# Squares by channel group, row sums in bf16 parts and a reciprocal bank by bank, in a two-layer local-similarity kernel

## The chip, the cores and the metric

The kernel runs on the 8 cores of one Trainium2 chip. Each core works on its own part of the data and none waits for another. The metric is the device time in microseconds (us) of the slowest core. The engines of a core are TensorE (PE in the profile, its weight loads PEld), VectorE (DVE), ScalarE (ACT), GpSimd (POOL) and SyncE (SP), which only issues transfers here. Each runs its own instructions in order; between engines, semaphores hold them.

## The reference

The input x is 2 images of 256 x 256 pixels with 384 channels, f32. Two equal layers follow each other:

```python
# _gn: normalise over (rows, columns, 12 channels) in 32 groups, no scale or shift
# box_sum(v, axis, w): sliding sum of width w, zero padded
s = box_sum(box_sum(x, 1, 1), 2, 5)                 # over 5 pixels of a row
num = box_sum(s * s, 3, 20)                         # over 20 channels
d = box_sum(box_sum(box_sum(x * x, 1, 1), 2, 5), 3, 20)
denum = d * norm[None, :, :, None]                  # norm: how many pixels the 5 cover
return jnp.nan_to_num(num / denum, nan=1.0)

x = x + layer(_gn(x))      # layer 0
x = x + layer(_gn(x))      # layer 1
```

## The kernel before

A core takes one image and a slab of 132 channels (11 groups of 12): 128 of them in the input of layer 0, 120 of its output; layer 1 reads 120 and gives 108. The partitions hold the pixels of half an image row. A tile is 16 image rows (32 segments of 132 channels); there are 16 tiles and 8 buffers for them (slots). A block is 4 image rows, 8 segments, so a layer has 64 blocks; q counts blocks over both layers (0 to 63 and 64 to 127), and a visit is the work on one tile, 4 blocks.

First all tiles are loaded once and VectorE measures their group statistics. Then each layer runs over its blocks, tile by tile, and for each block q does this:

- **Squares.** GpSimd subtracts the group mean (`centre`, `centred`, line 287), ScalarE squares the result in two instructions of 512 elements (`squares`, 354).
- **t.** TensorE sums the squares over 5 pixels of a row, with the square as weights and a band matrix moving, f32 (`squares_summed`, 515). The output is transposed: channels on the partitions.
- **Three parts of t.** ScalarE takes t in bf16 (`top`, 364), VectorE the rest (`mid`, 733), GpSimd what the upper half of mid leaves (`low`, 306).
- **den.** TensorE sums the three parts over 20 channels: 24 bf16 matmuls (`den_summed`, 559).
- **s and num.** TensorE sums the raw rows over 5 pixels, f32 (`rows_summed`, 539), ScalarE scales, shifts and squares (`take_s`, `sT`, 372), and TensorE sums over channels, f32 (`num_summed`, 576).
- **Ratio.** ScalarE guesses 1/den by a logarithm (413) and an exponential (419). VectorE improves the guess with two products (`approach`, 689, and `refine`, 698), and multiplies by num (`weigh`, 711). GpSimd adds the ratio to the rows in place (`add_ratio`, 298).

The order is written out by hand. In the round of block q each engine does: TensorE t(q+1), den(q), s(q+1), num(q); ScalarE top(q+1), log and exponential of q, squares(q+2), sT(q+1); VectorE mid(q+1), the two products of q, weigh(q); GpSimd low(q+1), centre(q+3), add(q). In layer 0 VectorE has more: the outermost two channels are put right (718, 723), and in between it measures the statistics of the tile that the last visit gave, for layer 1 (613). Each of t, s, den and num has one PSUM buffer of two banks, so that t(q+1) waits for mid(q), den(q+1) for the second product of q, s(q+1) for sT(q), num(q+1) for weigh(q). SyncE stores the tiles that are replaced and fetches the next into their slots.

The outermost statements of the round on GpSimd and VectorE are quoted here; the functions stand below.

```python
for q in range(start, end):        # gpsimd
    if q + 1 < end:
        cut_low(q + 1)
    if q + 3 < end:
        centre(q + 3)
    add_ratio(q)
```

## Time and profile before

| | |
|---|---|
| time, median of 3 runs | 999.77 us (999.09 to 1000.07) |
| the profiled execution | 998.74 us, its span on the slowest core 996.9 us |
| spans of the 8 cores | 995.4 to 996.9 us |
| granted TensorE clock, mean | 0.996 to 0.997 of full |
| busy: TensorE, GpSimd, VectorE, ScalarE | 870.1, 799.3, 781.2, 704.9 us |
| f32 sums of s, t and num on TensorE (lines 539, 515, 576) | 256.1, 250.8, 249.5 us, 2048 instructions each |
| centring on GpSimd (line 287) | 294.6 us, 130 instructions |
| a tile fetched in the layers (2112 KB) | 9.7 us to landing from the first layer's output |

The loading and measuring takes the first 118 us or so. Layer 0 then runs to about 560 us, and layer 1 from about 570 us to the end. A row of the profile gives an instruction or a few merged ones: start, length, engine, source line, operation, what is written and read with the shapes, and in brackets how long the engine stood idle before it and who released it. Buffer numbers are left out of names; `shared` is the buffer of the guess and ratio, `sT` the squared s. An f32 matmul appears as two instructions. A row of busy times by stretch has the stretch, its length, the busy us and instructions of PE, PEld, DVE, ACT and POOL, the granted clock, the DMA share and GB/s.

### The profile page before, as it was taken

The page shows a single profiled execution, that of the slowest core. Times are in us where ns is not written, and L with a number is a line of the kernel's source. Part 1 is how long each engine was busy: PE and PEld are TensorE (multiplying, and loading weights), DVE is VectorE, ACT ScalarE, POOL GpSimd, SP SyncE. Part 2 cuts the span into 40 slices and gives each one's busy share as a digit, 9 for nine tenths or more (in the row PEclk, how much of TensorE's full clock was granted, in tenths as well). Part 3 has the DMA queues.
Part 4 walks back from the last instruction along what each step waited for, and adds up shares of the span by engine and source line. Part 5 has one row for each costly group of instructions (what it writes and reads, how often), then busy time and mean ns, then how long its engine had stood idle before and what let it go on. Part 6 is the DMA issues. An engine that isn't in the chain of part 4 may idle for free.

```text
span 996.9 us, 22512 instructions; the slowest of 8 cores (995.4 to 996.9 us)
## 1 busy us (share of the span) xinstructions
PE 870.1 (87%) x9266; PEld 855.2 (86%) x9266; DVE 781.2 (78%) x1083; ACT 704.9 (71%) x1177; POOL 799.3 (80%) x394
## 2 busy tenths in 40 slices
PE   0000499999999999999999899999999999999997
PEld 0000289999999999999999599999999999999997
DVE  4889768999999999999999867666667666676666
ACT  0000188888888888888887288888888888888885
POOL 0000179999999999999998499999999999999996
PEclk9999999999999999999999999999999999999999
DMA  9999302444444442000000004444434442211114
GB/s 290 344 338 338 107 2 88 145 144 146 153 149 164 162 164 88 2 2 2 2 2 2 1 2 176 173 176 151 162 144 179 156 173 88 88 70 70 71 66 164
DMA packets 9462, 123.27 MB, mean 124 GB/s; under 512 B 1168, under 2 KB 1424, under 8 KB 2192
## 3 DMA queue, kind: packets, MB, share of 16 engines
q1 hardware_dynamic: 9360, 121.82, 34.3%
q8 instruction: 74, 1.21, 0.5%
q14 instruction: 28, 0.23, 0.1%
HBM read 69.92 MB, written 51.90 MB: 122 GB/s over the span
## 4 chain that ended last, share of the span: by engine, by line
PE 79%; DVE 9%; DMA 8%; SPq 2%; ACT 1%; issue 1%; another core or an unknown queue 0%; POOL 0%; POOLq 0%; ACTq 0%; DVEq 0%
PE s_ps L539 21%; PE t_ps L515 21%; PE num_ps L576 21%; PE den_ps L559 14%; DMA tile<-x_dram 5%; DMA band_c<-bands_c_dram 4%; DVE stats L613 2%; DVE den_ps L689 1%; DVE shared L698 1%; DVE shared L711 1%; DVE mid L733 1%; PE t_ps L469 1%; PE num_ps L462 1%; SPq L241 1%; SPq L239 1%
## 5 line engine op out<-in xcount | busy, mean ns | idle before, releaser
L287 POOL TENSOR_TENSOR centred<-tile,mean_row 128x1024 f32<-128x1024 f32 (+3 forms) x130 | 294.6, 2268 | 125.1 <-DVE mean_row L649 125.1
L298 POOL TENSOR_TENSOR tile<-tile,shared 128x960 f32<-128x960 f32 (+1 forms) x129 | 272.1, 2110 | 32.5 <-DVE shared L711 32.5
L306 POOL TENSOR_TENSOR low<-mid 128x1024 bf16<-128x1024 f32 (+3 forms) x131 | 242.7, 1854 | 37.2 <-DVE mid L733 37.1
L539 PE MATMUL s_ps<-band_w,tile 128*128 128x130 f32 (+1 forms) x2048 | 256.1, 278 | 0.0
L515 PE MATMUL t_ps<-band_w,square 128*128 128x130 f32 (+1 forms) x2048 | 250.8, 275 | 1.6 <-DVE mid L733 1.6
L576 PE MATMUL num_ps<-band_c,sT 128*128 128x120 f32 (+1 forms) x2048 | 249.5, 275 | 0.0
L364 ACT ACTIVATE top<-t_ps,rvar_col 128x512 bf16<-128x512 f32 (+1 forms) x256 | 175.6, 687 | 96.3 <-PE t_ps L515 78.5
L576 PEld LDWEIGHTS num_ps<-band_c,sT 128*128 128x128 f32 (+1 forms) x2048 | 240.1, 193 | 0.1
L515 PEld LDWEIGHTS t_ps<-band_w,square 128*128 128x128 f32 (+1 forms) x2048 | 237.6, 187 | 2.7 <-DVE mid L733 1.8
L539 PEld LDWEIGHTS s_ps<-band_w,tile 128*128 128x128 f32 (+1 forms) x2048 | 237.2, 187 | 0.0
L733 DVE SCALAR_TENSOR_TENSOR mid<-t_ps,rvar_col,top 128x1024 f32<-128x1024 f32 (+3 forms) x131 | 164.7, 1258 | 92.5 <-ACT top L364 90.6
L613 DVE BATCH_NORM_STATS2 stats<-tile 128x6 f32<-128x384 f32 (+3 forms) x357 | 166.7, 522 | 24.6 <-DMA tile<-x_dram 24.6
L689 DVE SCALAR_TENSOR_TENSOR den_ps<-den_ps,shared 128x960 f32<-128x960 f32 (+1 forms) x129 | 143.1, 1109 | 52.6 <-ACT shared L419 51.3
L413 ACT ACTIVATE shared<-den_ps 128x480 f32<-128x480 f32 (+1 forms) x254 | 131.6, 549 | 56.4 <-DVE den_ps L718 56.4
L559 PE MATMUL den_ps<-band_b,top 128*128 128x120 bf16 (+1 forms) x1024 | 161.9, 214 | 3.5 <-DVE shared L698 2.9
L559 PE MATMUL den_ps<-band_b,low 128*128 128x120 bf16 (+1 forms) x1024 | 161.9, 214 | 0.0
L559 PE MATMUL den_ps<-band_b,mid 128*128 128x120 bf16 (+1 forms) x1024 | 161.7, 214 | 0.0
L372 ACT ACTIVATE sT<-s_ps,less_col,rstd_col 128x1024 f32<-128x1024 f32 (+1 forms) x128 | 153.4, 1199 | 0.4 <-PE s_ps L539 0.4
L711 DVE SCALAR_TENSOR_TENSOR shared<-num_ps,shared 128x960 f32<-128x960 f32 (+1 forms) x129 | 141.8, 1100 | 9.5 <-DVE num_ps L723 0.8
L698 DVE SCALAR_TENSOR_TENSOR shared<-den_ps,shared 128x960 f32<-128x960 f32 (+1 forms) x129 | 141.8, 1100 | 4.3
L354 ACT ACTIVATE square<-centred 128x512 f32<-128x512 f32 (+1 forms) x256 | 143.1, 610 | 2.2 <-POOL centred L287 2.2
L419 ACT ACTIVATE shared<-shared 128x480 f32<-128x480 f32 (+1 forms) x254 | 133.6, 580 | 0.0
(59 smaller groups left out, 393.0 us busy)
## 6 DMA issues: line engine op xcount, KB each, us to landing
tile<-x_dram SPq DMA_DIRECT2D x23, 2112.0 KB, 29.4
out_dram<-tile SPq DMA_DIRECT2D x15, 2112.0 KB, 7.1
first_layer_out<-tile SPq DMA_DIRECT2D x8, 2112.0 KB, 15.5
tile<-first_layer_out SPq DMA_DIRECT2D x8, 2112.0 KB, 9.7
tile<-x_dram SPq DMA_DIRECT2D x2, 1056.0 KB, 44.9
out_dram<-tile SPq DMA_DIRECT2D x3, 528.0 KB, 3.2
out_dram<-tile SPq DMA_DIRECT2D x2, 264.0 KB, 2.1
band_w<-bands_w_dram SPq DMA_DIRECT2D x1, 512.0 KB, 43.8
```

The lines of the kernel that those rows point to most:

```text
L287: nc.gpsimd.tensor_tensor(centred[q % 2][:, segs, 0:n], rows[:, segs, 0:n], mean_row[:, 0:n].unsqueeze(1).to_broadcast([P, count, n]), ALU ...
L298: nc.gpsimd.tensor_tensor(rows[:, segs, 0:n], rows[:, segs, 0:n], ratio[:, segs, :], ALU.subtract).then_inc(rows_out, 1)
L306: nc.gpsimd.tensor_tensor(low[q % 2][0:n, bank], mid[q % 2][0:n, bank], top_half(mid[q % 2][0:n, :])[:, bank], ALU.subtract).then_inc(low_ ...
L364: nc.scalar.activation(top[q % 2][0:n, bank], t_ps[0:n, bank], ACT.Copy, scale=rvar_col[0:n, :]).then_inc(t_taken, 1)
L372: nc.scalar.activation(sT[q % 2][0:n, :], s_ps[0:n, :], ACT.Square, bias=less_col[0:n, :], scale=rstd_col[0:n, :]).then_inc(s_taken, 1)
L515: last = nc.tensor.matmul(t_ps[0:n, into:into + WN], square[q % 2][:, (2 * b + r) * HALVES + j, 0:n], band_w[:, 1, j, at:at + WN], start=( ...
L539: last = nc.tensor.matmul(s_ps[0:n, into:into + WN], rows[:, (2 * b + r) * HALVES + j, 0:n], band_w[:, 0, j, at:at + WN], start=(r == 0 an ...
L559: last = nc.tensor.matmul(den_ps[:, b * BANK + s * m:b * BANK + (s + 1) * m], part, band_b[0:n, at:at + m], start=(s == 0 and i == 0), sto ...
L576: last = nc.tensor.matmul(num_ps[:, b * BANK + s * m:b * BANK + (s + 1) * m], sT[q % 2][0:n, pixels], band_c[0:n, at:at + m], start=(s == ...
L613: last = nc.vector.bn_stats(stats[:, k, column * 6:(column + 1) * 6], tile[:, :, CG * k:CG * (k + 1)])
L689: nc.vector.scalar_tensor_tensor(sums, sums, TINY, guess, ALU.add, ALU.mult).then_inc(near_done, 1)
L733: nc.vector.scalar_tensor_tensor(mid[q % 2][0:n, bank], t_ps[0:n, bank], rvar_col[0:n, :], top[q % 2][0:n, bank], ALU.mult, ALU.subtract). ...
```

## The change

Four things change.

1. **Squares.** Only the first two visits of a layer are centred on GpSimd as before (into the square buffer, which ScalarE then squares in place). For the later visits ScalarE squares (mean - x) straight from the tile, 12 channels at a time over all 32 segments, with the mean as its bias: 11 instructions a tile in layer 0 and 10 in layer 1, 2 or 3 of them in a round (`tile_squares`). The square buffers hold a whole tile each.
2. **s in three bf16 parts.** In the odd blocks of layer 0 from 11 on and in all of layer 1 from 67 on, s is summed from the upper half words of the rows, the upper half words of what is left (`rows_mid`) and the rest (`rows_low`), with a bf16 band: 24 bf16 matmuls in place of 8 f32 ones. GpSimd makes rows_mid in layer 0, VectorE in layer 1; rows_low is GpSimd's in both.
3. **Reciprocal.** In layer 1 the two products are made bank by bank, and den of the next block waits bank by bank.
4. **Slots.** 7 tile buffers in place of 8, so 9 tiles of a layer are replaced, not 8.

```diff
-SLOTS = 8
+SLOTS = 7
+CENTRED_VISITS = 2
...
+def top_half_rows(rows):
+
+    return rows.bitcast(BF16).rearrange("p s (c two) -> p s c two", two=2)[:, :, :, 1]
...
-        centred = [sb(f"centred{i}", [P, BSEG, P]) for i in range(2)]
-        square = [sb(f"square{i}", [P, BSEG, P]) for i in range(2)]
+        square = [sb(f"square{i}", [P, SEGS, P]) for i in range(2)]
+        rows_mid = [sb(f"rows_mid{i}", [P, BSEG, P]) for i in range(2)]
+        rows_low = [sb(f"rows_low{i}", [P, BSEG, P], BF16) for i in range(2)]
...
+        def wait_squared(engine, q, b):
+
+            visit, e = divmod(q, BLOCKS)
+            layer, v = divmod(visit, TILES)
+            if v < CENTRED_VISITS:
+                engine.wait_ge(rows_squared, 2 * (layer * CENTRED_VISITS * BLOCKS + v * BLOCKS + e) + b + 1)
+            else:
+                engine.wait_ge(tile_squared, sum(square_groups(u // TILES) for u in range(visit + 1)
+                                                 if u % TILES >= CENTRED_VISITS))
+
+        def squares_of(q, layer):
+
+            visit, e = divmod(q + 1, BLOCKS)
+            target = visit + 1
+            if visit // TILES != layer or target // TILES != layer or target % TILES < CENTRED_VISITS:
+                return target, range(0)
+            n = square_groups(layer)
+            return target, range(n * e // BLOCKS, n * (e + 1) // BLOCKS)
+        def in_thirds(q):
+
+            if q < NBLOCK:
+                return q % 2 == 1 and q >= CENTRED_VISITS * BLOCKS + 2
+            return q >= NBLOCK + 3
+
+        def thirds_until(q):
+            return sum(in_thirds(p) for p in range(q + 1))
+
+        split_blocks = [q for q in range(LAYERS * NBLOCK) if in_thirds(q)]
...
+                    if layer == 1:
+                        pool.wait_ge(t_summed, 2 * NBLOCK)
                     n = IN[layer]
                     for part in pieces(q, FIRST):
                         segs = slice(part.start * PSEG, part.stop * PSEG)
                         count = segs.stop - segs.start
-                        nc.gpsimd.tensor_tensor(centred[q % 2][:, segs, 0:n], rows[:, segs, 0:n],
+                        into = square[visit % 2][:, e * BSEG + segs.start:e * BSEG + segs.stop, 0:n]
+                        nc.gpsimd.tensor_tensor(into, rows[:, segs, 0:n],
                                                 mean_row[:, 0:n].unsqueeze(1).to_broadcast([P, count, n]),
                                                 ALU.subtract).then_inc(rows_centred, 1)
+
+                def cut_rows_mid(q):
+                    visit, e = divmod(q, BLOCKS)
+                    k = thirds_until(q) - 1
+                    rows = place(q)[1][:, :, 0:P]
+                    if visit % TILES >= SLOTS:
+                        pool.wait_ge(*fetched(visit))
+                    if k >= 2:
+                        pool.wait_ge(s_summed, split_blocks[k - 2] + 1)
+                    nc.gpsimd.tensor_tensor(rows_mid[k % 2][:], rows, top_half_rows(rows), ALU.subtract
+                                            ).then_inc(rows_mid_cut, 1)
+
+                def cut_rows_low(q):
+                    k = thirds_until(q) - 1
+                    pool.wait_ge(rows_mid_cut, k + 1)
+                    n = IN[q // NBLOCK]
+                    mid_rows = rows_mid[k % 2][:, :, 0:n]
+                    nc.gpsimd.tensor_tensor(rows_low[k % 2][:, :, 0:n], mid_rows, top_half_rows(mid_rows), ALU.subtract
+                                            ).then_inc(rows_low_cut, 1)
...
-                        if q + 3 < end:
+                        if q + 3 < start + CENTRED_VISITS * BLOCKS:
                             centre(q + 3)
+                        if layer == 0 and q + 3 < end and in_thirds(q + 3):
+                            cut_rows_mid(q + 3)
+                        if q + 2 < end and in_thirds(q + 2):
+                            cut_rows_low(q + 2)
...
+                        act.wait_ge(rows_centred, centred_half(q, b))
+                        part = square[visit % 2][:, e * BSEG + b * PSEG:e * BSEG + (b + 1) * PSEG, 0:n]
+                        nc.scalar.activation(part, part, ACT.Square).then_inc(rows_squared, 1)
+
+                def tile_squares(q):
+                    layer = q // NBLOCK
+                    visit, groups = squares_of(q, layer)
+                    if len(groups):
+                        if visit % TILES >= SLOTS:
+                            act.wait_ge(*fetched(visit))
+                        act.wait_ge(t_summed, 2 * BLOCKS * (visit - 1))
+                        rows = tiles[tile_of(visit) % SLOTS]
+                        for k in groups:
+                            c = slice(CG * k, min(CG * (k + 1), IN[layer]))
+                            nc.scalar.activation(square[visit % 2][:, :, c], rows[:, :, c], ACT.Square, scale=-1.0,
+                                                 bias=mean_row[:, CG * k:CG * k + 1]).then_inc(tile_squared, 1)
...
-                        if q + 2 < end:
+                        if q + 2 < start + CENTRED_VISITS * BLOCKS:
                             squares(q + 2)
+                        tile_squares(q)
...
+                    if in_thirds(q):
+                        pe.wait_ge(constants_set, 2)
+                        pe.wait_ge(rows_low_cut, thirds_until(q))
...
-                                last = nc.tensor.matmul(s_ps[0:n, into:into + WN],
-                                                        rows[:, (2 * b + r) * HALVES + j, 0:n],
-                                                        band_w[:, 0, j, at:at + WN], start=(r == 0 and j == 0),
-                                                        stop=(r == 1 and j == HALVES - 1), skip_group_check=True)
+                                seg = (2 * b + r) * HALVES + j
+                                if in_thirds(q):
+                                    k, band = (thirds_until(q) - 1) % 2, band_wb[:, j, at:at + WN]
+                                    parts = (top_half_rows(rows[:, :, 0:P])[:, seg],
+                                             top_half_rows(rows_mid[k][:])[:, seg], rows_low[k][:, seg, :])
+                                else:
+                                    parts, band = (rows[:, seg, 0:n],), band_w[:, 0, j, at:at + WN]
+                                height = P if in_thirds(q) else n
+                                for i, part in enumerate(parts):
+                                    last = nc.tensor.matmul(s_ps[0:height, into:into + WN], part, band,
+                                                            start=(r == 0 and j == 0 and i == 0),
+                                                            stop=(r == 1 and j == HALVES - 1 and i == len(parts) - 1),
+                                                            skip_group_check=True)
...
-                    else:
-                        pe.wait_ge(refined, q)
                     for b in range(2):
+                        if q > 0:
+                            pe.wait_ge(refined, counted_half(q - 1, SPLIT, b))
...
+                def cut_rows_mid(q):
+                    visit, e = divmod(q, BLOCKS)
+                    k = thirds_until(q) - 1
+                    rows = place(q)[1][:, :, 0:IN[1]]
+                    if visit % TILES >= SLOTS:
+                        dve.wait_ge(*fetched(visit))
+                    if k >= 2:
+                        dve.wait_ge(s_summed, split_blocks[k - 2] + 1)
+                    nc.vector.tensor_tensor(rows_mid[k % 2][:, :, 0:IN[1]], rows, top_half_rows(rows), ALU.subtract
+                                            ).then_inc(rows_mid_cut, 1)
...
+                        nc.vector.tensor_copy(band_wb[:], band_w[:, 0, :, :]).then_inc(constants_set, 1)
...
-                        approach(q)
-                        refine(q)
+                        for part in pieces(q, SPLIT):
+                            approach(q, part)
+                            refine(q, part)
                         if layer == 0:
                             whole_num(q)
                         weigh(q)
+                        if layer == 1 and q + 3 < end and in_thirds(q + 3):
+                            cut_rows_mid(q + 3)
```

The order of instructions changes at three places that matter below. On GpSimd in the middle of layer 0, before (two rounds: low is the third part of t, `centred` the centring, `tile` the add):

```order
L306 TENSOR_TENSOR low<-mid 128x1024
L287 TENSOR_TENSOR centred<-tile,mean_row 128x1024
L298 TENSOR_TENSOR tile<-tile,shared 128x8x120
L306 TENSOR_TENSOR low<-mid 128x1024
L287 TENSOR_TENSOR centred<-tile,mean_row 128x1024
L298 TENSOR_TENSOR tile<-tile,shared 128x8x120
```

and now, two rounds from block 8 on:

```order
L387 TENSOR_TENSOR low<-mid 128x1024
L361 TENSOR_TENSOR rows_mid<-tile 128x1024
L379 TENSOR_TENSOR tile<-tile,shared 128x8x120
L387 TENSOR_TENSOR low<-mid 128x1024
L369 TENSOR_TENSOR rows_low<-rows_mid 128x1024
L379 TENSOR_TENSOR tile<-tile,shared 128x8x120
```

The centring is gone, and rows_mid and rows_low stand in its place in turn.

On GpSimd near the start of layer 1, before, every round is this:

```order
L306 TENSOR_TENSOR low<-mid 120x1024
L287 TENSOR_TENSOR centred<-tile,mean_row 128x8x120
L298 TENSOR_TENSOR tile<-tile,shared 128x8x108
L306 TENSOR_TENSOR low<-mid 120x1024
L287 TENSOR_TENSOR centred<-tile,mean_row 128x8x120
L298 TENSOR_TENSOR tile<-tile,shared 128x8x108
```

and now, the rounds of q = 68, 69 and 70 (`square<-tile,mean_row` is the centring):

```order
L387 TENSOR_TENSOR low<-mid 120x1024
L349 TENSOR_TENSOR square<-tile,mean_row 128x8x120
L369 TENSOR_TENSOR rows_low<-rows_mid 128x8x120
L379 TENSOR_TENSOR tile<-tile,shared 128x8x108
L387 TENSOR_TENSOR low<-mid 120x1024
L369 TENSOR_TENSOR rows_low<-rows_mid 128x8x120
L379 TENSOR_TENSOR tile<-tile,shared 128x8x108
L387 TENSOR_TENSOR low<-mid 120x1024
L369 TENSOR_TENSOR rows_low<-rows_mid 128x8x120
```

In the rounds of 65 to 68 GpSimd has four instructions, later three.

On VectorE in layer 1, before (mid, the two products, the product with num):

```order
L733 SCALAR_TENSOR_TENSOR mid<-t_ps,rvar_col,top 120x1024
L689 SCALAR_TENSOR_TENSOR den_ps<-den_ps,shared 128x2x432
L698 SCALAR_TENSOR_TENSOR shared<-den_ps,shared 128x864
L711 SCALAR_TENSOR_TENSOR shared<-num_ps,shared 128x864
L733 SCALAR_TENSOR_TENSOR mid<-t_ps,rvar_col,top 120x1024
```

and now:

```order
L841 SCALAR_TENSOR_TENSOR mid<-t_ps,rvar_col,top 120x1024
L798 SCALAR_TENSOR_TENSOR den_ps<-den_ps,shared 128x432
L806 SCALAR_TENSOR_TENSOR shared<-den_ps,shared 128x432
L798 SCALAR_TENSOR_TENSOR den_ps<-den_ps,shared 128x432
L806 SCALAR_TENSOR_TENSOR shared<-den_ps,shared 128x432
L819 SCALAR_TENSOR_TENSOR shared<-num_ps,shared 128x864
L853 TENSOR_TENSOR rows_mid<-tile 128x8x120
L841 SCALAR_TENSOR_TENSOR mid<-t_ps,rvar_col,top 120x1024
```

The two products stand in halves, and rows_mid stands between the product with num and the next mid.

## Rows read from the trace of the kernel before

**Rows 1.** The page: busy tenths in 40 slices of the span.

```profile
PE   0000499999999999999999899999999999999997
...
DVE  4889768999999999999999867666667666676666
...
POOL 0000179999999999999998499999999999999996
```

**Rows 2.** Busy us of PE, PEld, DVE, ACT, POOL: ten blocks of each layer.

```profile
400.00:466.79 66.79, 66.79 (x723) 66.67 (x722) 60.35 (x85) 55.20 (x91) 64.11 (x31) 1.00 0.01 1
...
700.00:765.30 65.30, 65.30 (x722) 65.16 (x721) 44.66 (x41) 53.41 (x90) 60.61 (x31) 1.00 0.40 151
```

**Rows 3.** In order of time, one block of layer 0: start, us, what.

```profile
303.06 1.16 DVE L698 SCALAR_TENSOR_TENSOR shared<-den_ps,shared 128x960 f32<-128x960 f32 x1
...
304.81 0.22 PE L559 MATMUL den_ps<-band_b,top 128*128 128x120 bf16 x1
...
306.02 0.22 PE L559 MATMUL den_ps<-band_b,low 128*128 128x120 bf16 x1
...
306.07 2.01 PE L539 MATMUL s_ps<-band_w,tile 128*128 128x130 f32 x16
...
307.92 0.27 PE L576 MATMUL num_ps<-band_c,sT 128*128 128x120 f32 x1
```

**Rows 4.** In order of time, one block of layer 1.

```profile
805.71 0.21 PE L559 MATMUL den_ps<-band_b,top 120*128 120x108 bf16 x1
...
806.80 0.21 PE L559 MATMUL den_ps<-band_b,low 120*128 120x108 bf16 x1
...
806.85 1.99 PE L539 MATMUL s_ps<-band_w,tile 128*120 128x130 f32 x16
...
808.08 1.89 POOL L306 TENSOR_TENSOR low<-mid 120x1024 bf16<-120x1024 f32 x1 [0.48 <-DVE mid L733]
...
808.52 1.06 DVE L689 SCALAR_TENSOR_TENSOR den_ps<-den_ps,shared 128x864 f32<-128x864 f32 x1 [0.52 <-ACT shared L419]
...
808.68 1.93 PE L576 MATMUL num_ps<-band_c,sT 120*128 120x108 f32 x16
...
809.93 2.23 POOL L287 TENSOR_TENSOR centred<-tile,mean_row 128x960 f32<-128x960 f32 x1
...
812.12 2.02 POOL L298 TENSOR_TENSOR tile<-tile,shared 128x864 f32<-128x864 f32 x1
...
813.24 1.28 DVE L733 SCALAR_TENSOR_TENSOR mid<-t_ps,rvar_col,top 120x1024 f32<-120x1024 f32 x1 [1.41 <-ACT top L364]
```

**Rows 5.** Groups by line and form: VectorE in the whole span, ScalarE from 300 to 500.

```profile
L689 DVE SCALAR_TENSOR_TENSOR den_ps<-den_ps,shared 128x432 f32<-128x432 f32 x2 | 1.2, 616 | 1.2 <-ACT shared L401 1.2
...
L354 ACT ACTIVATE square<-centred 128x512 f32<-128x512 f32 x60 | 34.4, 628 | 0.0
```

**Rows 6.** In order of time, VectorE and GpSimd at the two starts and ends of layers.

```profile
119.06 4.82 POOL L287 TENSOR_TENSOR centred<-tile,mean_row 128x512 f32<-128x512 f32 x3 [118.62 <-DVE mean_row L649]
...
120.81 0.78 DVE L634 TENSOR_SCALAR extra_scale<-share_col,rstd_row 128x2 f32<-128x2 f32 x1
...
121.51 2.40 DVE L635 TENSOR_SCALAR extra_scale<-share_col,mean_row,rstd_row 128x3 f32<-128x3 f32 x1
...
131.02 0.68 DVE L681 TENSOR_TENSOR extra_addnum<-shared,extra_addnum 128x512 f32<-128x512 f32 x1
...
546.17 2.22 POOL L298 TENSOR_TENSOR tile<-tile,shared 128x960 f32<-128x960 f32 x1 [2.57 <-DVE shared L711]
546.99 1.43 DVE L627 COPY stats<-lane_mv 128x11 f32<-128x11 f32 x1
...
548.33 0.17 DVE L628 TENSOR_SCALAR stats<-lane_mv 128x11 f32<-128x11 f32 x1
```

**Rows 7.** In order of time, TensorE at the end of layer 0.

```profile
553.20 0.23 PE L559 MATMUL den_ps<-band_b,top 128*128 128x120 bf16 x1 [2.93 <-DVE shared L698]
...
554.62 3.48 PE L576 MATMUL num_ps<-band_c,sT 128*128 128x120 f32 x16
```

87 lines of the change are left out of this document (48 added, 39 removed).

## The prediction

> **What bounds the kernel now.** I read the page first, then the busy times of two stretches, then one block of each layer in order of time, and last the rows in which VectorE and GpSimd meet. The profiled execution took 998.74 us, 1.84 around its span of 996.9 and 1.03 under the median of 999.77; sums below are made against 998.74 and 1.0 is added at the end. The page shows TensorE at nine tenths in both layers, VectorE at nine in layer 0 and six in layer 1, GpSimd at nine in both [rows 1]. The stretches make it exact [rows 2]: in ten blocks of layer 0 (66.79 us) TensorE is busy for all of it, GpSimd for 64.11, VectorE 60.35, ScalarE 55.20; in ten blocks of layer 1 (65.30) TensorE again for all, GpSimd 60.61, ScalarE 53.41, VectorE 44.66. So a block costs 6.68 and 6.53 us, both TensorE's. GpSimd leaves 0.27 and 0.47 us of a block free.
>
> **TensorE's saving.** An f32 s sum holds TensorE from 306.07 to 307.92, 1.85 us [rows 3], in layer 1 from 806.85 to 808.68, 1.83 us [rows 4]. The new form is 24 bf16 matmuls of 130 columns. den is 24 of the same kind: in layer 0 (120 columns) the first starts at 304.81 and the last at 306.02, so 52.6 ns each over 23 steps; in layer 1 (108 columns) 805.71 to 806.80, 47.4 ns. That is 0.43 ns a column, so 130 columns give 56.9 ns and 24 give 1.37 us. den's middle part already reads every second half word as weights, at this pace. A changed block saves 0.48 us in layer 0 and 0.46 in layer 1. Blocks changed: in layer 0 the odd ones from 11 to 63, 27; in layer 1 those from 67 to 127, 61. If TensorE alone counted: 27 x 0.48 = 13.0 and 61 x 0.46 = 28.1, 41 us.
>
> **Layer 0, what the other engines allow.** GpSimd loses the centring (4.82 us for two blocks [rows 6]) and gets rows_mid in one block, rows_low in the next. rows_low is like low, 1.9 us [rows 4]; rows_mid has low's inputs and the centring's output, so between 1.9 and 2.4. With low and the add it is busy for at most as long as before. VectorE has 6.04 us of work a block on average; blocks of TensorE now alternate between 6.68 and 6.20, mean 6.44. The tightest chain is den, logs, powers, the two products, next den: the second product starts at 303.06 and lasts 1.16, and the next den starts at 304.81, 0.59 later, more than the 0.48 that a block is shortened by [rows 3]. Near the layer's end VectorE also joins statistics, and I leave 1 us for that. ScalarE squares a tile in 11 instructions of up to 384 elements; 512 elements took 628 ns [rows 5]. Below zero there is nothing to bound: 384 elements cost no more than 512, so 11 x 0.63 / 4 = 1.73 us a block at most, against 34.4 / 30 = 1.15 now; ScalarE idles 1.16 us a block [rows 2], which hides the 0.6. Without that cover it would cost 0.6 x 112 blocks = 67 us. In layer 1 it is 10 instructions, 10 x 0.63 / 4 = 1.58 against some 1.1, so at most 5.34 + 0.48 = 5.82 us of work in a block of 6.07. Layer 0: 13.0 - 1 = **12 us gained**. Seven slots, not eight: one tile more is stored and fetched again. A later tile has some 16 blocks, about 100 us, between its request and its first use, so nothing; in the opening six or seven requests are still outstanding, nothing. band_wb's copy falls where VectorE waits for the first top anyway.
>
> **Layer 1, GpSimd and VectorE.** VectorE waits 1.41 us ahead of mid [rows 4]. There the change puts rows_mid, 960 elements with both inputs in SBUF. The one such VectorE row of size, 512 elements at 131.02, took 0.68 us with GpSimd idle [rows 6]. A further element costs about 1.03 ns (864 elements take 1.06 us [rows 4], 432 take 0.616 [rows 5], so 0.44 for 432), and 448 more give 1.15 us; from start to start I count 1.1. Each product by bank costs 2 x 0.616 in place of 1.06, 0.17 more, of which neighbours that overlap by some 0.1 give back half. VectorE: 4.47 now [rows 2] + 1.1 + 0.15 = 5.7 us of work, under 6.07.
>
> The question is whether it can run beside GpSimd. The trace has three rows that speak to it [rows 6]. Two tensor_scalars of 2 and 3 elements took 0.78 and 2.40 us while GpSimd centred; they ended about when its second and third piece did (119.06 + 4.82 = 123.88; the third began near 121.5). A copy of 11 elements took 1.43 us, from 546.99 to 548.42, beside a GpSimd add that ended at 548.39; the tensor_scalar right behind it took 0.17. So some VectorE instructions stand until GpSimd's running instruction is over, and get in between two of its instructions that follow at once. Those three have one input each. Every large VectorE instruction of the loop has at most one input in SBUF and none is stretched. No row has two SBUF inputs beside a busy GpSimd. From below the price is nothing (it then lasts what it lasts alone), from above a full exclusion. I take exclusion, as the rows that show the two engines meeting on SBUF at all show just that.
>
> The Trainium skill, "SBUF — State Buffer", section "Who interferes with whom", says that a VectorE instruction with two SBUF inputs contends with a GpSimd instruction that reads SBUF, and that one of them blocks fully until the other ends. The trace shows the blocking, in the three rows named, but not for this kind of instruction. By that rule the sum is the forecast's; if it did not hold here, the sum would be rival (a)'s.
>
> With exclusion GpSimd's block is its own work plus the hold. Work now: 6.06; less the centring (809.93 to 812.12, 2.19 [rows 4]); plus rows_low with 960 elements, low's 1.89 x 960/1024 = 1.77 (2.19 if it runs at the centring's pace): 5.64. Plus 1.1 for the hold: **6.74 us a block**, 0.21 more than now, and over TensorE's 6.07. Does VectorE get in without a further round? It ends its third product, asks for rows_mid, and GpSimd is at the end of rows_low or waits for that very product; then comes mid (1.28) while GpSimd adds (2.02), and low finds mid ready. VectorE has 6.74 - 5.7 = 1.0 us for waiting. So GpSimd's sum sets the pace.
>
> The first two visits of layer 1 still centre on GpSimd. In four blocks (those of q = 65 to 68) it has low, the centring, rows_low and the add: 6.74 + 2.19 = 8.93, 2.40 over now, 9.6 in all. Its slack ahead of den is 2.3 (low starts at 808.08, takes 1.90, the next den starts 6.53 after 805.71, at 812.24 [rows 4]): 7.3 us lost. TensorE's gaps are near 2.9 us there. After a gap of 2.93 at 553.20 a num sum took 3.48 us [rows 7] in place of 1.93 [rows 4], nearly what 1.2 GHz in place of 2.4 would give; while GpSimd sets the pace I price that at nothing.
>
> Sum of layer 1: 7.3 for the centring blocks, 56 x 0.21 = 11.8 for the rest, about 2 for hand-overs (an estimate, 60 x 0.03), less 3 x 0.46 = 1.4 for the last three blocks, which have no hold: 19.7 us lost. Against 12 gained that is 998.74 + 7.7 = 1006.4, and with the 1.0 to the median **1007 us**. The range of this case: a hold of 1.0 and full layer 0 gain give 1000; rows_low at the centring's pace adds 60 x 0.42 = 25, to 1032, which is far from the row of its like (low, with a bf16 input and output); I take 1000 to 1022.
>
> **Rivals.**
> (a) No exclusion for two inputs. Then TensorE sets 6.07 us in layer 1: 28.1 less the four centring blocks (4 x (7.83 - 6.53) = 5.2, less the slack 2.3, and their saving of 1.9) about 5, is 23 gained, with 12 of layer 0: 998.74 - 35 + 1 = 965. For it: the unstretched loop instructions. Against: the three rows. Range 958 to 972.
> (b) The hold falls mostly into time that GpSimd waits, or the two share by element. Layer 1 then stays near TensorE's or the present pace: 6.53 less 0 to 0.2, so 990 (980 to 998). Against: with 5.64 of work and a hold, GpSimd has no wait left over.
> (c) VectorE loses the race: the add goes first (2.02), then rows_mid 1.1, then mid 1.28 with GpSimd idle. A block is then 6.74 + 1.28 = 8.0 and the time 998.74 - 12 + 7 + 56 x 1.5 = 1078. Against: the tensor_scalar that got in between two pieces.
> (d) The squares by tile bind ScalarE. Its cover in layer 0 is 1.15 + 1.16 less the 0.24 by which blocks shorten, 2.07 us a block, so they pass it above 2.07 / 2.75 = 0.75 us each. At 0.80 that is 0.13 a block over 52 blocks, 7 us more than the forecast, 1014. Against: 512 elements took 0.63.
>
> **Chances.** The forecast with its own range 0.53, of which 0.03 lies under the time before by more than 0.2% and 0.05 within it; (a) 0.27; (b) 0.12; (c) 0.05; (d) 0.03. The ends of the range: 960, which holds nearly all of (a), to 1024. A difference of 0.2% is what a measurement of this kernel can tell from none: three runs lie within 0.1%. Faster: 0.27 + 0.12 + 0.03 = 0.42. Same: 0.05. Slower: 0.45 + 0.05 + 0.03 = 0.53.
>
> **What would show it.** After: the s sum at about 1.37 us; layer 0 at 6.44 a block, layer 1 at 6.7. In layer 1 the mean of rows_mid on VectorE well over 1.15 us (it stands behind GpSimd), or GpSimd's instruction beside it longer, and TensorE idle before den on low. Wrong if rows_mid is 1.15 us with a GpSimd instruction running across it; then 965. Wrong also if TensorE waits in layer 0 on VectorE's products.

## The result and the profile after

The changed kernel took 1008.86 us in the median of 4 runs (1007.94 to 1009.19), the kernel before beside it 999.92. The ratio is 1.0089, with a 95% interval of 1.0072 to 1.0107: slower by 9 us. The forecast was 1007 us. Its sum came out nearly right, but two of its terms did not, and they cancel: it counted 12 us gained in layer 0, of which nothing came, and 14 us lost in the steady part of layer 1 (11.8 and 2 for hand-overs), where 1.2 us were gained.

The page of the changed kernel, busy tenths in 40 slices of a span of 1007.0 us, answers to [rows 1]:

```profile
PE   0000499999999999999999797999999999999997
...
DVE  4788868999999999999999777999999999999997
...
POOL 0000178788888988898888499999999999999998
```

VectorE is now as full in layer 1 as TensorE (before: six or seven tenths), GpSimd less full in layer 0. The chain that ended last tells who holds the end, by engine, before and after:

```profile
PE 79%; DVE 9%; DMA 8%; SPq 2%; ACT 1%; issue 1%; another core or an unknown queue 0%; POOL 0%; POOLq 0%; ACTq 0%; DVEq 0%
```

```profile
POOL 38%; PE 34%; DMA 9%; DVE 9%; ACT 7%; issue 2%; SPq 1%; POOLq 0%; ACTq 0%; DVEq 0%
```

Before, TensorE had 79% of that chain. GpSimd now has 38%, about one half of that; in layer 1 it is GpSimd that is never idle (next rows). The busy times in stretches of 66 us, layer 0 and layer 1, with the columns of [rows 2] (stretch, length, then PE, PEld, DVE, ACT and POOL):

```profile
400.00:466.00 66.00, 64.76 (x759) 64.32 (x759) 59.73 (x84) 57.22 (x98) 58.59 (x31) 1.00 0.10 35
...
700.00:766.00 66.00, 63.77 (x820) 62.34 (x819) 64.27 (x72) 57.08 (x97) 66.00 (x31) 1.00 0.49 190
```

In layer 1 GpSimd is busy for all 66.00 us, and TensorE no longer. In layer 0 no engine is: TensorE lacks 1.24 us, and GpSimd has over 7 us free. Something waits there on order, not on load.

**Where the 10 us of the profiled executions went** (span 996.9 to 1007.0). GpSimd's `low` starts once a block, so its starts count blocks on both traces. These rows, GpSimd in order of time, are the lows of blocks 0, 63, 64, 66, 70 and 126, first of the kernel before, then of the changed one:

```profile
126.61 2.04 POOL L306 TENSOR_TENSOR low<-mid 128x512 bf16<-128x512 f32 x2 [2.73 <-DVE mid L733]
...
549.98 1.89 POOL L306 TENSOR_TENSOR low<-mid 128x1024 bf16<-128x1024 f32 x1 [1.59 <-DVE mid L733]
...
574.48 2.04 POOL L306 TENSOR_TENSOR low<-mid 120x512 bf16<-120x512 f32 x2 [0.37 <-DVE mid L733]
...
586.09 1.89 POOL L306 TENSOR_TENSOR low<-mid 120x1024 bf16<-120x1024 f32 x1 [0.48 <-DVE mid L733]
...
612.21 1.89 POOL L306 TENSOR_TENSOR low<-mid 120x1024 bf16<-120x1024 f32 x1 [0.47 <-DVE mid L733]
...
977.82 1.89 POOL L306 TENSOR_TENSOR low<-mid 120x1024 bf16<-120x1024 f32 x1 [0.47 <-DVE mid L733]
```

```profile
127.63 2.04 POOL L387 TENSOR_TENSOR low<-mid 128x512 bf16<-128x512 f32 x2 [2.74 <-DVE mid L841]
...
552.35 1.89 POOL L387 TENSOR_TENSOR low<-mid 128x1024 bf16<-128x1024 f32 x1 [1.59 <-DVE mid L841]
...
578.11 2.04 POOL L387 TENSOR_TENSOR low<-mid 120x512 bf16<-120x512 f32 x2 [0.69 <-DVE mid L841]
...
591.31 1.89 POOL L387 TENSOR_TENSOR low<-mid 120x1024 bf16<-120x1024 f32 x1
...
626.05 1.89 POOL L387 TENSOR_TENSOR low<-mid 120x1024 bf16<-120x1024 f32 x1
...
990.49 1.90 POOL L387 TENSOR_TENSOR low<-mid 120x1024 bf16<-120x1024 f32 x1
```

| stretch | before, us | after, us | difference | forecast |
|---|---|---|---|---|
| to the first low | 126.61 | 127.63 | +1.0 | 0 |
| blocks 0 to 63 (layer 0) | 423.37 | 424.72 | +1.4 | -12 |
| crossing, 63 to 64 | 24.50 | 25.76 | +1.3 | 0 |
| 64 to 66 | 11.61 | 13.20 | +1.6 | 0 |
| 66 to 70 (centring on GpSimd and parts) | 26.12 | 34.74 | +8.6 | +7.3 |
| 70 to 126 | 365.61 | 364.44 | -1.2 | +11.8 and 2 |
| from there to the end of the span | 19.05 | 16.55 | -2.5 | -1.4 |

The two large misses stand in lines 2 and 6, with opposite signs. Both traces are of the slowest core. Line 3 is a little smaller in the mean of the 8 cores (24.97 and 25.76 us, so +0.8).

**Layer 1, steady.** The changed kernel in order of time, GpSimd and VectorE:

```profile
797.32 1.78 POOL L369 TENSOR_TENSOR rows_low<-rows_mid 128x960 bf16<-128x960 f32 x1
...
798.22 1.90 DVE L853 TENSOR_TENSOR rows_mid<-tile 128x960 f32<-128x960 f32 x1
...
799.07 2.94 POOL L379 TENSOR_TENSOR tile<-tile,shared 128x864 f32<-128x864 f32 x1
...
801.97 1.90 POOL L387 TENSOR_TENSOR low<-mid 120x1024 bf16<-120x1024 f32 x1
803.82 1.79 POOL L369 TENSOR_TENSOR rows_low<-rows_mid 128x960 bf16<-128x960 f32 x1
```

rows_mid is asked for at 798.22, while GpSimd is in rows_low. It ends at 800.12, 1.02 us after rows_low's end at 799.10. The add that starts then takes 2.94 us, where it took 2.02 before [rows 4]. So each stands for the other, as the forecast had it. That VectorE stands for GpSimd, the tensor_scalars of [rows 6] had shown. A block is 803.82 - 797.32 = 6.50 us, GpSimd's three instructions back to back.

**Layer 0.** The changed kernel, one block, in order of time: ScalarE's log, exponential and three squares by channel group, with TensorE's num beside them and its t behind them.

```profile
334.65 1.04 ACT L509 ACTIVATE shared<-den_ps 128x480 f32<-128x480 f32 x2 [0.79 <-DVE den_ps L826]
335.57 1.10 ACT L515 ACTIVATE shared<-shared 128x480 f32<-128x480 f32 x2
...
335.60 2.00 PE L686 MATMUL num_ps<-band_c,sT 128*128 128x120 f32 x16
...
336.56 1.51 ACT L450 ACTIVATE square<-tile,mean_row 128x384 f32<-128x384 f32 x3
...
338.21 2.02 PE L613 MATMUL t_ps<-band_w,square 128*128 128x130 f32 x16 [0.62 <-ACT square L450]
```

t starts 0.14 us after the last square of the tile has ended (338.07), so it is the squares that it waits for. That is once a visit, since the squares of the other blocks have been made with it. The lows of layer 0 come 6.27, 7.04, 6.71 and 6.69 us apart: one block is shorter by 0.41, and the other block that bf16 parts should shorten gives its saving and more back to the wait (7.04). Their sum of 26.71 is as long as four blocks were before (4 x 6.68 = 26.72).

### The profile page after: what moved, and what is told of

It is laid out like the page before. It is cut to its first block, busy times and chain, and to the rows that moved or that the text cites. A ratio compares the mean times of both kernels' runs of the same rounds, so it can differ in the third digit from the quotient of the medians.

```text
span 1007.0 us, 24382 instructions; the slowest of 8 cores (1003.7 to 1007.0 us)
## 1 busy us (share of the span) xinstructions
PE 849.9 (84%) x9970; PEld 825.4 (82%) x9970; DVE 894.3 (89%) x1271; ACT 733.9 (73%) x1247; POOL 807.4 (80%) x397
## 4 chain that ended last, share of the span: by engine, by line
POOL 38%; PE 34%; DMA 9%; DVE 9%; ACT 7%; issue 2%; SPq 1%; POOLq 0%; ACTq 0%; DVEq 0%
POOL tile L379 16%; POOL low L387 11%; PE t_ps L613 11%; POOL rows_low L369 10%; PE num_ps L686 8%; PE den_ps L669 7%; PE s_ps L649 7%; DMA tile<-x_dram 6%; DMA band_c<-bands_c_dram 3%; DVE stats L723 2%; ACT square L450 2%; ACT shared L509 2%; ACT shared L515 1%; DVE den_ps L798 1%; DVE shared L806 1%
## 5 line engine op out<-in xcount | busy, mean ns | idle before, releaser
L379 POOL TENSOR_TENSOR tile<-tile,shared 128x960 f32<-128x960 f32 (+1 forms) x129 | 325.7, 2525 | 55.5 <-DVE shared L819 55.5
L613 PE MATMUL t_ps<-band_w,square 128*128 128x130 f32 (+1 forms) x2048 | 253.2, 276 | 10.8 <-ACT square L450 9.0
L686 PE MATMUL num_ps<-band_c,sT 128*128 128x120 f32 (+1 forms) x2048 | 253.3, 277 | 0.0
L798 DVE SCALAR_TENSOR_TENSOR den_ps<-den_ps,shared 128x432 f32<-128x432 f32 (+1 forms) x192 | 151.9, 791 | 19.5 <-ACT shared L515 18.5
L369 POOL TENSOR_TENSOR rows_low<-rows_mid 128x960 bf16<-128x960 f32 (+1 forms) x88 | 162.8, 1850 | 0.0
L450 ACT ACTIVATE square<-tile,mean_row 128x384 f32<-128x384 f32 (+1 forms) x294 | 158.5, 603 | 0.0
L806 DVE SCALAR_TENSOR_TENSOR shared<-den_ps,shared 128x432 f32<-128x432 f32 (+1 forms) x192 | 151.9, 791 | 6.6
L649 PE MATMUL s_ps<-band_wb,tile 128*128 128x130 bf16 x704 | 126.4, 222 | 19.0 <-POOL rows_low L369 13.8
L349 POOL TENSOR_TENSOR square<-tile,mean_row 128x1024 f32<-128x1024 f32 (+3 forms) x18 | 36.9, 2059 | 126.1 <-DVE mean_row L759 126.1
```

The source lines that it names most:

```text
L369: nc.gpsimd.tensor_tensor(rows_low[k % 2][:, :, 0:n], mid_rows, top_half_rows(mid_rows), ALU.subtract).then_inc(rows_low_cut, 1)
L379: nc.gpsimd.tensor_tensor(rows[:, segs, 0:n], rows[:, segs, 0:n], ratio[:, segs, :], ALU.subtract).then_inc(rows_out, 1)
L450: nc.scalar.activation(square[visit % 2][:, :, c], rows[:, :, c], ACT.Square, scale=-1.0, bias=mean_row[:, CG * k:CG * k + 1]).then_inc(ti ...
L613: last = nc.tensor.matmul(t_ps[0:n, into:into + WN], square[visit % 2][:, e * BSEG + (2 * b + r) * HALVES + j, 0:n], band_w[:, 1, j, at:at ...
L649: last = nc.tensor.matmul(s_ps[0:height, into:into + WN], part, band, start=(r == 0 and j == 0 and i == 0), stop=(r == 1 and j == HALVES - ...
L686: last = nc.tensor.matmul(num_ps[:, b * BANK + s * m:b * BANK + (s + 1) * m], sT[q % 2][0:n, pixels], band_c[0:n, at:at + m], start=(s == ...
```

## Experiments

Times on other chips differ (the kernel before took 997.8 to 1000.3 us), so each run is given with the ratio to the kernel before on its own chip; the changed kernel stands at 1.0089. An expectation in us was made for the first chip.

**Squares a round earlier.** The wait in layer 0 was the first suspect.

```diff
-            visit, e = divmod(q + 1, BLOCKS)
+            visit, e = divmod(q + 2, BLOCKS)      # in squares_of
```

> The changed kernel with one edit: each tile's squares by channel group are made one round earlier (squares_of counts from q + 2 in place of q + 1). Theory: in layer 0 the bf16 parts do shorten two blocks of four by 0.48 us, but once a visit t waits some 0.9 us for the last squares of the tile; with the squares a round earlier that wait goes, 13 or 14 visits x 0.9 = 12 us, so 1008.9 - 12 = 997 us, and the blocks of layer 0 alternate near 6.2 and 6.68 us. Layer 1, which GpSimd paces, stays at 6.50. Rival: VectorE or the den chain holds layer 0 at 26.7 us a visit whatever the squares do; then the time stays within 2 us of 1008.9.

Measured: 995.53 us, ratio 0.9977 (0.9968 to 0.9987), 11 us under the changed kernel by ratio. The stretch of layer 0, with the columns of before:

```profile
400.00:466.00 66.00, 66.00 (x775) 65.87 (x773) 62.09 (x89) 58.10 (x101) 60.70 (x32) 1.00 0.01 4
```

TensorE is busy for all of it, and the lows come 6.27 and 6.66 us apart in turn (mean of 48 blocks 6.49, before 6.68). Blocks 0 to 63 take 413.9 us, 10.8 under the changed kernel. One changed index gives back most of what the forecast had counted for layer 0: against the kernel before it is 9.5 us, not 12. From block 54 on the lows come about 6.65 apart again, where VectorE's instructions, with the statistics among them, follow each other without a gap. The rival (VectorE or the den chain) falls for the blocks ahead of these: VectorE's work fits, at 62.09.

**Parts from block 71 on.** The start of layer 1.

```diff
-            return q >= NBLOCK + 3
+            return q >= NBLOCK + 7      # in in_thirds
```

> The changed kernel with one edit: in layer 1 the bf16 parts begin at block 71 in place of 67, after the last centring on GpSimd. Theory: the four blocks of 8.7 us at the start of layer 1 (low, centring, rows_low and add on GpSimd, and VectorE's rows_mid) go back to about 6.5, so 4 x 2.15 = 8.6 us less: 1000 us. Rival: these blocks are long because TensorE's clock falls at the start of the layer or because the layer starts late; then under 3 us change, 1006 or more.

Measured: 998.10 us, ratio 1.0003 (0.9993 to 1.0012), 8.6 us under the changed kernel by ratio. Its GpSimd in order of time, in the blocks that were long:

```profile
594.15 1.89 POOL L387 TENSOR_TENSOR low<-mid 120x1024 bf16<-120x1024 f32 x1 [0.47 <-DVE mid L841]
596.00 2.23 POOL L349 TENSOR_TENSOR square<-tile,mean_row 128x960 f32<-128x960 f32 x1
598.18 2.02 POOL L379 TENSOR_TENSOR tile<-tile,shared 128x864 f32<-128x864 f32 x1
600.68 1.89 POOL L387 TENSOR_TENSOR low<-mid 120x1024 bf16<-120x1024 f32 x1 [0.47 <-DVE mid L841]
```

6.53 us a block again, where the changed kernel has 8.68. Blocks 66 to 70 take 26.5 us in place of 34.7. So the four long blocks are GpSimd's fourth instruction and the hold, not the clock.

**The exclusion: two inputs in SBUF or one.** A pair with the same order. In both VectorE makes rows_mid ahead of the product with num; in the second, rows_mid's other input lies in PSUM. That kernel leaves the middle part of the rows out. The operation (minimum, not difference) and the type of the second input (f32, not bf16) change with it.

```diff
 # both
+                        if layer == 1 and q + 3 < end and in_thirds(q + 3):
+                            dve.wait_ge(num_done, q + 1)
+                            cut_rows_mid(q + 3)
                         weigh(q)
-                        if layer == 1 and q + 3 < end and in_thirds(q + 3):
-                            cut_rows_mid(q + 3)
 # the second alone, in cut_rows_mid (960 elements either way)
-                    nc.vector.tensor_tensor(rows_mid..., rows, top_half_rows(rows), ALU.subtract
+                    nc.vector.tensor_tensor(rows_mid..., rows, both_banks(num_ps, 0)..., ALU.min
```

> The changed kernel, but in layer 1 VectorE makes rows_mid ahead of its product with num, not behind it, with a wait for num. It is the partner of the next run and has the same order and both inputs in SBUF. Theory (VectorE with two SBUF inputs and GpSimd exclude each other): rows_mid still takes well over 1.1 us in the mean or some GpSimd instruction is lengthened by some 0.9, and layer 1's blocks are 6.5 us or more, since the add waits for the product behind it: 1009 to 1035 us. Rival (no exclusion, rows_mid only long in its old place): rows_mid 1.1 us, blocks near 6.07, 985 us.

> As the run before, but rows_mid's second input is num in PSUM and its operation min, so that one input is in SBUF; the elements are as many. It leaves the middle part of the rows out: rows_mid holds other numbers. Theory: with one SBUF input nothing is excluded, rows_mid takes 1.1 us, GpSimd's add 2.02, and layer 1's blocks from 71 on fall to TensorE's 6.07 (GpSimd's own sum is 5.6): 56 x 0.43 + 4 x 0.9 = 28 us less than the changed kernel, about 981 us. Rival (VectorE's extra work or its place sets the pace, not the port): no faster than the run with two SBUF inputs by more than 3 us.

Measured: 1008.10 us (1.0105; 1.0085 to 1.0125) with two inputs in SBUF, 985.03 us (0.9874; 0.9854 to 0.9894) with one. The first in order of time:

```profile
801.84 1.38 DVE L853 TENSOR_TENSOR rows_mid<-tile 128x960 f32<-128x960 f32 x1
...
800.31 1.89 POOL L387 TENSOR_TENSOR low<-mid 120x1024 bf16<-120x1024 f32 x1
802.16 2.70 POOL L369 TENSOR_TENSOR rows_low<-rows_mid 128x960 bf16<-128x960 f32 x1
804.83 2.04 POOL L379 TENSOR_TENSOR tile<-tile,shared 128x864 f32<-128x864 f32 x1
```

and the second:

```profile
800.99 1.14 DVE L853 TENSOR_TENSOR rows_mid<-tile,num_ps 128x960 f32<-128x960 f32 x1
...
799.05 1.90 POOL L387 TENSOR_TENSOR low<-mid 120x1024 bf16<-120x1024 f32 x1
800.91 1.79 POOL L369 TENSOR_TENSOR rows_low<-rows_mid 128x960 bf16<-128x960 f32 x1
803.18 2.03 POOL L379 TENSOR_TENSOR tile<-tile,shared 128x864 f32<-128x864 f32 x1 [0.48 <-DVE shared L819]
```

With two inputs in SBUF the hold has moved along with rows_mid: now rows_low is the long one, 2.70 us, and the add takes 2.04 again. The block is 6.51. With one input rows_mid takes 1.14 us and lies wholly beside rows_low, which is not longer than alone (1.79); the block falls to 6.16, TensorE is busy throughout, and GpSimd waits 0.48 us once more. That is what the forecast's rival (a) expected of layer 1, at 6.07 us a block. The second run was expected at 981 us; its ratio puts it at 987 on the first chip, 6 over, since TensorE's block is 6.16 and not 6.07. This pair is what shows the exclusion for an instruction with two SBUF inputs. The differences in operation and type were not tried by themselves; with two SBUF inputs rows_mid takes 1.15 us where it doesn't have to wait (the shortest ones of the changed kernel), so they hardly change its own length. The Trainium skill's rule that such an instruction contends with a GpSimd instruction that reads SBUF ("SBUF — State Buffer", section "Who interferes with whom") holds here as it is stated, at 0.91 us of GpSimd's time for 960 elements.

**No parts in layer 0, and none in layer 1.** Each takes one half of the change back.

```diff
 # first
-                return q % 2 == 1 and q >= CENTRED_VISITS * BLOCKS + 2
+                return False
 # second
-            return q >= NBLOCK + 3
+            return False
```

> The changed kernel without bf16 parts in layer 0 (its s sums all f32), two small buffers cleared at the start. Theory: in the changed kernel the two shortened blocks of a visit give back what they save in one wait of t for the tile's last squares; with f32 sums t is due 0.48 us later in that block, so the wait shrinks by as much and only the other block gets longer: 13 visits x 0.48 = 6 us over the changed kernel, which stands at about 1.009 of the kernel before, so about 1.015. Rival: the parts save in layer 0 all of their 13 us and something else lost it; then 1.022.

Measured: 1011.49 us, ratio 1.0111 (1.0096 to 1.0126). The lows come 6.68, 7.07, 6.71 and 6.68 us apart, so a visit has 27.14 us, 0.43 over the changed kernel's; blocks 11 to 63 take 354.4 us, 4.4 more. The whole is 2.2 us slower by ratio, where 6 were expected and 13 by the rival, though the two intervals overlap. Two things make up the gap to the 4.4: the crossing of the layers takes 25.0 us here and 25.8 with the parts, and blocks 64 to 66 take 11.9 in place of 13.2, because no core of this run shows the long t sum at the start of layer 1 (below). The long block is there with f32 sums too, and t's wait has shrunk (0.62 us with the parts):

```profile
339.97 2.02 PE L613 MATMUL t_ps<-band_w,square 128*128 128x130 f32 x16 [0.19 <-ACT square L450]
```

> The changed kernel without bf16 parts in layer 1 (its s sums all f32, no rows_mid on VectorE, no rows_low there). Theory: layer 1 goes back to TensorE's 6.53 us a block, 0.03 over the changed kernel's 6.50, and the four long blocks at its start go: 56 x 0.03 - 8.6 = 7 us less than the changed kernel, 1.002 of the kernel before. What is left over 1 is layer 0 (1), the crossing of the layers (1) and the opening. Rival: the parts save time in layer 1 beyond its start; then no less than the changed kernel's 1.009.

Measured: 1001.73 us, ratio 1.0037 (1.0022 to 1.0052), 5 us under the changed kernel (7 expected). Layer 1 has 6.53 us a block, and 66 to 70 are 26.2 us. From the low of block 126 to the end it takes 18.6 us, 2.0 more than with the parts, which the expectation had left out. So in layer 1 the parts bring 0.03 us a block and 2 us at the end, and cost 8.6 at the start.

**Whole products in layer 1.**

```diff
-        SPLIT = range(NBLOCK, 2 * NBLOCK)
+        SPLIT = LAST
```

> The changed kernel with the reciprocal's two products of layer 1 made whole, as before the change, but for the last block. Theory: GpSimd sets layer 1's pace and VectorE has room (5.7 of 6.5 us), so the bank by bank form neither costs nor saves: within 1.5 us of the changed kernel (1.009 of the kernel before). Rival: the halves are what lets VectorE reach rows_mid in time, and whole products make a block 0.1 to 0.3 us longer: 6 to 18 us slower.

Measured: 1009.68 us, ratio 1.0090 (1.0073 to 1.0107), the changed kernel's to a tenth of a per mille. The bank by bank form is neither help nor harm while GpSimd sets the pace: rows_mid just takes longer, 2.17 us in place of 1.90 in a steady block, since VectorE comes to it sooner.

**Seven slots.** The kernel before with seven tile buffers.

```diff
-SLOTS = 8
+SLOTS = 7      # with the waits for loads and stores that go with it
```

> The kernel before the change with seven tile buffers in place of eight, nothing else. The 8 cores of the profiles of before and of the changed kernel, on one chip, differ by 1.4 us in the mean at their first low (125.2 and 126.6 us). Theory: seven outstanding loads in the opening, not eight, cost that: 1.0 to 1.5 us, and nothing later (6.68 and 6.53 us a block). Rival: it is scatter of the loading; then within 0.5 us.

Measured: 997.88 us, ratio 0.9999 (0.9990 to 1.0008). The theory falls, the rival stands: the 1.0 us of the opening is not the slots'. On that chip the first low came at 124.3 us in the mean of the cores, and at 124.2 in the run without parts in layer 1, which has the rest of the change. On one chip the cores of one run lie 2 us and more apart there (124.1 to 126.6 before), so the 1.0 us is scatter as far as these runs can tell. The crossing 63 to 64 took 25.13 us here in the mean of the cores, near the 24.97 of before; with the parts in layer 0 it took 25.6 to 25.8 in every run, and 24.54 without them. So about 0.8 us of it goes with the parts in layer 0; why, no run shows.

**Parts as far as GpSimd allows.** The squares a round earlier, and from block 71 on parts in three blocks of four, in six of seven, and in four of five.

```diff
-            visit, e = divmod(q + 1, BLOCKS)
+            visit, e = divmod(q + 2, BLOCKS)
...
-            return q >= NBLOCK + 3
+            return q >= NBLOCK + 7 and q % 4 != 2      # q % 7 != 2, q % 5 != 2
```

> The changed kernel with the squares a round earlier, in layer 1 the parts from block 71 on and there in three blocks of four. Theory (GpSimd's work and the hold set layer 1): a block with parts costs GpSimd 6.50 us, one without 3.84, so the mean is 5.84 and TensorE sets the pace with 6.07 x 3/4 + 6.53 / 4 = 6.19, with 0.05 more for what a block with one SBUF input still showed over it: 56 x 0.27 = 15 us less than parts in all. With 11 us for the squares and 8.6 for the start: 1007 - 35 = 972 us, 0.974 of the kernel before. Rival: the hold costs VectorE's chain and not GpSimd's sum, so blocks with parts stay at 6.50: mean 6.5, 987 us.

> As the run before, with parts in six blocks of seven. Theory: GpSimd 6.50 x 6/7 + 3.84 / 7 = 6.12, TensorE 6.07 x 6/7 + 6.53 / 7 = 6.14, so both at the same load; 56 x 0.05 = 3 us under three of four if neither waits for the other, 969 us, and up to 4 us over it if GpSimd's lag over six blocks (6 x 0.43 = 2.6 us) outruns the slack ahead of den (2.3). Rival as before: 6.5 us a block and 987.

> The changed kernel with the squares a round earlier and in layer 1 parts in four blocks of five from block 71 on. Three of four gave 6.21 us a block with TensorE never idle, six of seven 6.28 with waits. Theory: GpSimd 6.50 x 4/5 + 3.84 / 5 = 5.97, TensorE 6.07 x 4/5 + 6.53 / 5 = 6.16, so 6.16 to 6.20 and 1 to 3 us under three of four: 0.971 to 0.973 of the kernel before. Rival: a run of four blocks with the hold already uses up the slack (4 x 0.43 = 1.7 of 2.3 us, less what other waits take); then as six of seven, 0.975.

Measured: three of four 974.30 us, ratio 0.9735 (0.9721 to 0.9750); six of seven 976.07, 0.9756 (0.9741 to 0.9770); four of five 971.95, 0.9738 (0.9725 to 0.9751). The stretch of layer 1, of three of four and of four of five:

```profile
700.00:766.00 66.00, 66.00 (x818) 65.85 (x817) 60.28 (x73) 59.01 (x100) 61.33 (x30) 1.00 0.52 199
```

```profile
700.00:766.00 66.00, 66.00 (x846) 65.68 (x844) 60.31 (x72) 59.55 (x102) 63.54 (x31) 1.00 0.49 194
```

TensorE is busy throughout and GpSimd has 4.7 and 2.5 us to spare. The means of blocks 71 to 126 are 6.21, 6.22 and, with six of seven, 6.28 us. These are close to TensorE's own work. A block with parts holds it for 6.12 us and one without for 6.53 (from the first matmul of each sum to that of the next), so three of four give 6.22, four of five 6.20 and six of seven 6.18. The expectations had 6.07 for a block with parts; the 0.05 us is explained below. Four of five missed its 6.16 to 6.20 for this reason and by 0.02 of waiting; six of seven loses 0.1 a block to waits ahead of den, after four or five blocks with parts in a row. Three of four and four of five are equal by what was measured, and both beat the kernel before by 26 us and the changed kernel by 35.

## Why the prediction came out as it did

- **s in bf16, 1.37 us.** Right for the sum itself: the first bf16 matmul of an s sum starts at 799.20 and num at 800.56, 1.36 us. But the saving of a block was put at 0.48 and 0.46 us and is 0.43 and 0.41. num takes 0.05 more behind a bf16 s than behind an f32 one. TensorE in order of time, before and with the squares a round earlier (num and t; then the first bf16 matmul of s, num and t):

```profile
307.92 1.94 PE L576 MATMUL num_ps<-band_c,sT 128*128 128x120 f32 x16
309.69 1.96 PE L515 MATMUL t_ps<-band_w,square 128*128 128x130 f32 x16
```

```profile
327.50 0.22 PE L649 MATMUL s_ps<-band_wb,tile 128*128 128x130 bf16 x1
...
328.86 2.00 PE L686 MATMUL num_ps<-band_c,sT 128*128 128x120 f32 x16
330.69 1.96 PE L613 MATMUL t_ps<-band_w,square 128*128 128x130 f32 x16
```

  Before, s and num take 309.69 - 306.07 = 3.62 us [rows 3]; now 330.69 - 327.50 = 3.19. That is 0.43 less, and num's part is 1.83 where it was 1.77.
- **Layer 0, 12 us gained.** Wrong: +1.4 measured. The step that failed is "ScalarE idles 1.16 us a block, which hides the 0.6". ScalarE does have that time, but ahead of its log, waiting for den, and the squares stand behind log and exponential. The chain den, log, exponential, squares, t of the next round had next to no slack in the kernel before:

```profile
301.71 1.15 ACT L354 ACTIVATE square<-centred 128x512 f32<-128x512 f32 x2
...
303.01 1.96 PE L515 MATMUL t_ps<-band_w,square 128*128 128x130 f32 x16
```

  The squares ended at 302.86 and t started 0.15 us later, and 0.14 is what the hand-over takes where t does wait (338.07 to 338.21). So the slack was 0.01. The new squares are 1.51 us in that place, not 1.15, and the shorter s and num ask for t 0.43 us sooner: 0.36 + 0.43 - 0.01 = 0.78. That closes: from num's start to t's start it is 338.21 - 335.60 = 2.61 us in the block that waits, and 1.83 where TensorE goes on. With f32 sums the same working gives 0.35, and the row there has 0.19 of idle time in place of 0.62, 0.43 less. The prediction called the chain through the two products the tightest (0.59 us) and did not look at this one. That the squares' position was the cause is shown by the run with the squares a round earlier. It gave back 10.8 us of the 13.4; the rest is the 0.05 of num in 27 blocks (1.4), and the last five odd blocks, which save nothing in that run either and for which 1 us was left.
- **The price of a square.** Right: up to 0.63 us was taken, 0.61 us measured (384 elements). It is the place that mattered.
- **VectorE and GpSimd exclude each other.** Right, and shown by the pair of runs. It was taken from three rows of one-input instructions. Whether those meet GpSimd in the same way, no run tests; that the inference held may in part be luck.
- **6.74 us a block in layer 1.** The mechanism is right, the size is off: 6.50. The hold was taken at 1.1 us, from VectorE's own duration; GpSimd's instruction got longer by 0.91 (2.70 against 1.79). In the rows above 1.05 us of rows_mid lie beside the add, which is 0.92 longer; that GpSimd starts up during the other 0.13 is a guess. GpSimd's own work is 5.59 from start to start and not 5.64, and the hand-overs, estimated at 0.03, are nothing. 6.50 - 5.59 = 0.91 closes the sum. The 0.24 us and the 0.03 for hand-overs are 15 us over 56 blocks, which is the whole of line 6. So the parts in layer 1 are a tie with before, 6.50 to 6.53, and not a loss.
- **The centring blocks, +7.3.** Right in mechanism and near in size: four blocks of 8.68 against 8.93, so 8.6 us over before between lows, where the forecast had 9.6. It took 2.3 of slack ahead of den off that. GpSimd's lows can't show this slack, as they count GpSimd's time. On TensorE, from the start of num(64) to that of num(75), it is 79.1 us against 71.8, 7.3 more (6.9 to 7.7 over the cores). The run from 71 on shows the cause.
- **The clock at the start of layer 1.** Priced at nothing. In the changed kernel's slowest core the second t sum of layer 1 took 3.44 us, where it took 2.04 before, and the granted clock was 0.78 in the stretch from 580 to 586, so part of it at the lower of the two levels (1.2 and 2.4 GHz). Before, the stretch has 1.00. The stretch, with the columns of [rows 2], the granted clock behind POOL's busy time, then that t sum in order of time, and last the same sum on core 3 of the same run:

```profile
580.00:586.00 6.00, 6.00 (x58) 5.93 (x57) 2.62 (x4) 4.27 (x9) 3.94 (x3) 0.78 0.01 3
```

```profile
578.75 3.44 PE L613 MATMUL t_ps<-band_w,square 128*120 128x130 f32 x16 [1.66 <-DVE mid L841]
```

```profile
578.18 2.04 PE L613 MATMUL t_ps<-band_w,square 128*120 128x130 f32 x16 [1.66 <-DVE mid L841]
```

  Four of the eight cores have the long sum (3.40 to 3.70 us), four have 2.03 or 2.04 (core 3 has a granted clock of 1.00 from 580 to 586); blocks 64 to 66 take 13.2 to 13.5 us on the first and 11.8 on the others, and the spans are 1005.3 to 1007.0 and 1003.7 to 1004.8. So 1.4 of the +1.6 is this, and the time goes by the slowest core. The idle time ahead of the sum is 1.66 us on both kinds of core, so the gap alone doesn't decide it. No core has it in the kernel before and without parts in layer 0 (gap 1.56), nor in the run with parts from 71 on (gap 1.64). What sets it off is open: no run isolates it.
- **Slots, band_wb's copy, the products by bank.** Priced at nothing in the sum, and so it is: the slots and the products by two runs, the copy only in that the first low comes no later with it (124.2 and 124.3 us on one chip).

So the total of 1007 against 1008.9 is close by luck: layer 0 came out 13.4 us worse than forecast and the steady part of layer 1 15.0 us better. Lines 1, 3 and 4 add 3.9 us that were priced at nothing: scatter of the opening (1.0), the crossing (1.3, of which 0.8 stays in the mean of the cores), and the clock (1.4 of 1.6). The sign rests in part on what was predicted: GpSimd's four instructions at the start of layer 1 cost 8.6 us between lows, and the exclusion takes from layer 1 the 0.41 us a block that bf16 parts give to TensorE. That layer 0 did not outweigh this was not predicted.

## What to carry to other kernels

Idle time of an engine covers added work only where it stands: ask what the engine waits for ahead of it and who waits for the instruction behind it, and take the slack of that place from the trace, less the time of the hand-over (here 0.15 - 0.14 = 0.01 us), not the idle share (1.16 us). Before giving VectorE an instruction with two SBUF inputs beside a busy GpSimd, add most of its length to GpSimd's sum as well. Where a step shortens one engine and lengthens another, do it in such a share of the blocks that neither waits for the other (three of four or four of five here), and not in all.

## What the runs showed of the hardware that was not expected

- The hold is shorter than VectorE's instruction: rows_mid with 960 elements takes 1.15 us where it doesn't have to wait, and lengthens GpSimd's instruction by 0.91.
- A waiting VectorE instruction got in between two GpSimd instructions that followed at once, and never had to stand for a second one: over all cores rows_mid took at most 2.79 us in layer 1 of the changed kernel, 1.64 over its own length, and the shortest GpSimd instruction beside it takes 1.78.
- GpSimd's rate hangs on the types: rows_mid with 1024 elements, one f32 and one bf16 input and an f32 output, took 1.90 us, the same as low with a bf16 output, and the centring with two f32 inputs 2.37 (the add, two f32 inputs that are whole buffers, 2.02 for 864 elements, the same pace). Among these forms the second input's type counts, not the output's.
- An f32 sum on TensorE took 0.05 us more behind a bf16 sum than behind an f32 one: s behind den 1.85 us and t behind num 1.80 before, with the same columns, and num 1.83 behind a bf16 s against 1.77.
